# Output projection of three sixteen-head attention stages: compact activations by transfer, or padded weights and no transfer

**Profile.** One profiled execution on the slowest core, in us unless ns is written; L12 is line 12 of the kernel. 1 busy time (PEld: TensorE's weight loads), 2 busy tenths in 40 slices (PEclk: granted clock), 3 DMA queues, 4 the chain that ended last, 5 costly groups with the idle time before them and its releaser, 6 DMA issues. The chain is left out here.

```text
span 3090.2 us, 37073 instructions
## 1 busy us (share of the span) xinstructions
PE 2275.9 (74%) x13354; PEld 1486.1 (48%) x13361; DVE 1718.2 (56%) x4380; ACT 973.0 (31%) x1717; POOL 823.0 (27%) x770
## 2 busy tenths in 40 slices
PE   6877699888877755676787674667676677677886
PEld 3544388735534432462454333556565556434332
DVE  3753300157645656336574765577776677427486
ACT  0133122210340312222024461344444444324343
POOL 1000200130001007451000005766666666203000
PEclk9989599999988967897799886888888888889898
DMA  7200335337007134544300105211111121100000
GB/s 184 66 21 0 109 140 194 126 81 178 14 16 195 28 152 149 179 147 156 62 10 20 68 36 136 52 49 49 51 40 49 44 53 47 45 29 1 0 0 27
DMA packets 126825, 232.15 MB, mean 75 GB/s; under 512 B 38777, under 2 KB 76537, under 8 KB 122560
## 3 DMA queue, kind: packets, MB, share of 16 engines
q1 hardware_dynamic: 73552, 125.12, 14.3%
q0 software_dynamic: 51952, 100.65, 10.9%
q10 hardware_dynamic: 1152, 4.19, 0.3%
HBM read 245.59 MB, written 66.72 MB: 101 GB/s over the span
## 5 line engine op out<-in xcount | busy, mean ns | idle before, releaser
L2935 POOL DMA_INDIRECT L2f_G<-in_L2f_table,L2f_idx x512 | 532.0, 1039 | 276.7 <-issue 159.9
L2992 PE MATMUL psum<-L2f_G,L2f_diag 128*128 128x256 f32 x768 | 258.8, 505 | 261.0 <-ACT L2f_diag L3122 142.2
L2992 PEld LDWEIGHTS psum<-L2f_G,L2f_diag 128*128 128x128 f32 x768 | 192.4, 258 | 320.8 <-ACT L2f_diag L3122 156.2
L3256 DVE CUSTOM_DVE_ANT_0 L2f_junk<-L2f_G,L2f_X 128x256 bf16<-128x256 f32 x512 | 183.4, 421 | 17.5 <-remote 8.4
L2392 POOL DMA_INDIRECT picks_x<-L1f_rows,L1f_put x64 | 71.4, 1116 | 239.4 <-ACT L1f_rows L2482 220.2
L3122 ACT ACTIVATE L2f_diag<-const,L2f_actd 128x128 f32<-128x128 f32 x400 | 123.8, 388 | 26.6 <-DVE L2f_actd L3270 13.5
L1165 PE MATMUL psum<-constb 128*128 128x256 bf16 x512 | 91.2, 283 | 44.0 <-PEq L977 9.3
L2969 PE MATMUL psum<-xT,L2f_mw 128*128 128x256 f32 x512 | 122.8, 384 | 0.0
L1651 PE MATMUL psum<-L0f_xeT,L0f_we 128*128 128x256 f32 x480 | 109.0, 386 | 0.9 <-DVE L0f_xeT L1686 0.9
L1664 PE MATMUL psum<-L0f_we,L0f_h 128*128 128x256 f32 x480 | 106.1, 379 | 0.0
L1338 ACT ACTIVATE L1a_PT<-psum 128x1536 f32<-128x1536 f32 x32 | 46.4, 1451 | 187.6 <-PE psum L1308 187.6
(11 more groups left out here) (663 smaller groups left out, 5012.7 us busy)
## 6 DMA issues: line engine op xcount, KB each, us to landing
L1f_we<-in_L1f_w SPq DMA_DIRECT2D x32, 384.0 KB, 13.2
picks_x<-zeros SPq DMA_DIRECT2D x16, 544.0 KB, 8.8
L1f_xe<-picks_x SPq DMA_DIRECT2D x32, 272.0 KB
picks_y<-zeros SPq DMA_DIRECT2D x16, 512.0 KB, 6.3
L2f_G<-in_L2f_table,L2f_idx POOLq DMA_INDIRECT x512
slots_x<-zeros POOLq DMA_DIRECT2D x8, 512.0 KB, 7.6
L1f_wb<-in_L2x_w SPq DMA_DIRECT2D x1, 4096.0 KB
L1f_g<-picks_y ACTq DMA_DIRECT2D x8, 512.0 KB, 12.8
```

The lines of the kernel that those rows point to most:

```text
L2935: nc.gpsimd.indirect_dma_start(out=G[:, h, k, :], out_offset=None, in_=ins["L2f_table"], in_offset=bass.IndirectOffsetOnAxis(ap=IDX[:, t, ...
L2992: mm = nc.tensor.matmul(ps[:, MIX + t % 2, 0:D], diag[:, i % 2, k, :], row[:, D:2 * D], start=(h == 0 and k == 0), stop=(h == HEADS - 1 an ...
L3256: e = VE.tensor_tensor_reduce(out=junk[:, k, :], in0=row[:, 0:D], in1=X[:, t % 3, :], scale=1.0, scalar=0.0, op0=ALU.mult, op1=ALU.add, ac ...
```

**Starting point.**

| what | value |
|---|---|
| device time, median of 3 | 3104.82 us |
| the profiled execution: its own time, its span | 3092.02 us, 3090.2 us |
| TensorE busy | 2275.9 us (74%) |
| TensorE weight load busy | 1486.1 us (48%) |
| VectorE busy | 1718.2 us (56%) |
| ScalarE busy | 973.0 us (31%) |
| GpSimd busy | 823.0 us (27%) |
| granted TensorE clock, mean | 0.863 |
| output projection matmuls, each of L1a, L1x, L2a | 32 instructions, median 592 ns |
| transfers AT to ATc in L1a | 128, 1.8 us from issue to landing (median) |

**Reference program.**

```python
# L1_attn: causal, rotary, no bias        (L1a in the kernel)
Q, K = rope(x @ qw), rope(x @ kw); V = x @ vw            # 16 heads x 16
attn = softmax(Q K^T / 4, causal) V
return merged(attn) @ ow

# L1_xattn: 120 context keys, biases      (L1x)
return merged(softmax(q k^T / 4) v) @ w_o + b_o

# L2_attn: causal, keys and values from a latent of 64, biases   (L2a)
return merged(softmax(q k^T / 4, causal) v) @ Wo + bo
```

**Modification.** The output weights are laid out with 32 rows a head, 16 of weights and 16 of zeros, so they have four blocks of 128 rows instead of two. The projection multiplies them with AT itself, over four blocks. The copies to ATc and the waits on them are gone in the three stages; the stage L0a (`mix`) keeps both. The code blocks stay as they are. The centring of the output weights, on VectorE at the start of each stage, runs over four blocks of 256 columns instead of two. The packed weights of each stage are 512 columns longer.

```diff
-    "L1a": columns(... ("wo", 2 * 256)),
+    "L1a": columns(... ("wo", 4 * 256)),          # the same in L1x and L2a
...
-            mid = sb("mid", [P, DH + 1], F32, part) if not mix else None
+            mid = sb("mid", [P, G4 + 1], F32, part) if not mix else None
...
-                        centre(nc, link, w["wo"], DH, mid, ...)
+                        centre(nc, link, w["wo"], G4, mid, ...)
...
-        ATc = sb("ATc", [P, DH, T])
+        ATc = sb("ATc", [P, DH, T]) if mix else None
...
-                @block.sync
-                def _(sp):
-                    for u, (x, g) in enumerate(units):
-                        cols = slice(x * outw, (x + 1) * outw)
-                        sp.wait_ge(s["at_done"].sem, s["at_done"].at(u + 1))
-                        for h in range(4 * g, 4 * g + 4):
-                            sp.dma_start(ATc[compact_rows(h), h // 8, cols], AT[padded_rows(h), g, cols]) \
-                                .then_inc(s[f"laid_a{u // per_chunk}"].sem, 16)
+                if mix:
+                    (the same block.sync and block.gpsimd, for L0a alone)
...
-                        for k in range(NCH if mix else n + 1):
-                            pe.wait_ge(s[f"laid_a{k}"].sem, s[f"laid_a{k}"].at(64 * per_chunk))
+                        if mix:
+                            for k in range(NCH):
+                                pe.wait_ge(s[f"laid_a{k}"].sem, s[f"laid_a{k}"].at(64 * per_chunk))
+                        groups = DH if mix else G4
                         for o in range(DH):
-                            for g in range(DH):
+                            for g in range(groups):
...
-                                    src = ATc[:, g, n * CH:(n + 1) * CH]
+                                    src = AT[:, g, n * CH:(n + 1) * CH]
                                 mm = nc.tensor.matmul(ps[:, 4 + 2 * (n % 2) + o, :], w["wo"][:, g * D + o * P:g * D + o * P + P],
-                                                      src, start=(g == 0), stop=(g == DH - 1))
+                                                      src, start=(g == 0), stop=(g == groups - 1))
...
+def _head_rows(a):
+    out = np.zeros((HEADS, HP, a.shape[1]), a.dtype)
+    out[:, :HD] = a.reshape(HEADS, HD, a.shape[1])
+    return _rows(out.reshape(HEADS * HP, a.shape[1]))
...
-                       wv=_rows(g("vw")), wo=_rows(g("ow")))
+                       wv=_rows(g("vw")), wo=_head_rows(g("ow")))      # the same in L1x and L2a
```

More of the change, by code:

```diff
@@ L68 @@
     "L1a": columns(("wq", 2 * 256), ("wqs", 2 * 256), ("wk", 2 * 256), ("wks", 2 * 256), ("wv", 2 * 256),
-                   ("wo", 2 * 256)),
-    "L1x": columns(("wq", 2 * 256), ("wk", 2 * 256), ("wv", 2 * 256), ("wo", 2 * 256),
+                   ("wo", 4 * 256)),
+    "L1x": columns(("wq", 2 * 256), ("wk", 2 * 256), ("wv", 2 * 256), ("wo", 4 * 256),
                    ("bq", 2), ("bk", 2), ("bv", 256), ("bo", 2), ("bow", 256)),
-    "L2a": columns(("wq", 2 * 256), ("wkd", 2 * 128), ("bkd", 2), ("wk", 256), ("wv", 256), ("wo", 2 * 256),
+    "L2a": columns(("wq", 2 * 256), ("wkd", 2 * 128), ("bkd", 2), ("wk", 256), ("wv", 256), ("wo", 4 * 256),
                    ("bq", 2), ("bk", 2), ("bv", 256), ("bo", 2), ("bow", 256)),
@@ L1097, in _ @@
                         link = Chain(dve, s["dve_chain"])
-                        centre(nc, link, w["wo"], DH, mid, w["bo"] if out_bias else None, w["bow"] if out_bias else None)
+                        centre(nc, link, w["wo"], G4, mid, w["bo"] if out_bias else None, w["bow"] if out_bias else None)
                         s["dve_chain"].base += link.n
@@ L1276, in heads_stage, with _ @@
             with nc.Block() as block:
-                @block.sync
-                def _(sp):
-                    for u, (x, g) in enumerate(units):
-                        cols = slice(x * outw, (x + 1) * outw)
-                        sp.wait_ge(s["at_done"].sem, s["at_done"].at(u + 1))
-                        for h in range(4 * g, 4 * g + 4):
[L1283 to L1287, removed]
+                if mix:
+                    @block.sync
+                    def _(sp):
+                        for u, (x, g) in enumerate(units):
+                            cols = slice(x * outw, (x + 1) * outw)
+                            sp.wait_ge(s["at_done"].sem, s["at_done"].at(u + 1))
+                            for h in range(4 * g, 4 * g + 4):
+                                sp.dma_start(ATc[compact_rows(h), h // 8, cols], AT[padded_rows(h), g, cols])\
+                                    .then_inc(s[f"laid_a{u // per_chunk}"].sem, 16)
+                    @block.gpsimd
+                    def _(pool):
                         c.fill_slots(pool)
@@ L1407, in heads_stage @@
             s["out_ready"].base += NCH
-            for n in range(NCH):
-                s[f"laid_a{n}"].base += 64 * per_chunk
+            if mix:
+                for n in range(NCH):
+                    s[f"laid_a{n}"].base += 64 * per_chunk
 def moe_top1_stage(nc, c, ins):
@@ L3618, in layout @@
     f["w_L1a"] = _pack("L1a", wq=_rows(g("qw")), wqs=_rows(g("qw")[:, swap]), wk=_rows(g("kw")), wks=_rows(g("kw")[:, swap]),
-                       wv=_rows(g("vw")), wo=_rows(g("ow")))
+                       wv=_rows(g("vw")), wo=_head_rows(g("ow")))
     g = lambda n: v["L1_xattn_" + n]
     f["w_L1x"] = _pack("L1x", wq=_rows(g("w_q")), wk=_rows(g("w_k")), wv=_rows(g("w_v")),
-                       wo=_rows(g("w_o")), bq=_col(g("b_q")), bk=_col(g("b_k")),
+                       wo=_head_rows(g("w_o")), bq=_col(g("b_q")), bk=_col(g("b_k")),
                        bv=_wide(g("b_v")), bo=_col(g("b_o")), bow=_wide(g("b_o")))
@@ L3625, in layout @@
     f["w_L2a"] = _pack("L2a", wq=_rows(g("Wq")), wkd=_rows(g("Wkd")), bkd=g("bkd").reshape(2, 64).T,
-                       wk=g("Wku")[:, :D], wv=g("Wku")[:, D:], wo=_rows(g("Wo")),
+                       wk=g("Wku")[:, :D], wv=g("Wku")[:, D:], wo=_head_rows(g("Wo")),
                        bq=_col(g("bq")), bk=_col(g("bku")[:D]), bv=_wide(g("bku")[D:]),
```

**Effect.** New time over old: 1.0063, so slower.

The changed kernel took 3118.98 us (median of 22 runs, 3105.9 to 3138.86), the kernel before in the same comparison 3100.8 us (22 runs, 3082.53 to 3116.54). The ratio is 1.0063, 95% interval 1.0043 to 1.0083: slower by 13 to 26 us. (A ratio here is estimated from all the runs and need not be the quotient of the two medians.) Single executions of one kernel differ by a little over 1%, so the two profiled executions (3090.2 and 3103.8 us) are compared stretch by stretch and not by their ends.

A forecast was written before the change was run, and what follows sets the result against it. The prediction took the projection to be bound by TensorE, with matmuls and weight loads back to back. Its sum was 3104.8 + 41.3 - 20 = 3126 us; it forecast 3125 us, 3114 to 3133, with chance 0.85 of slower.

The forecast's parts named there:

- The added matmuls: Output projection in L1a, L1x, L2a: 16 more matmuls a stage, 32 instructions at 0.43 us, 13.8 us each, 41.3 in all.
- The wait for the transfers: Between attention and projection: gaps of 11.4, 3.6, 10.7 us less 1.9 each return 9.5 + 1.7 + 8.8 = 20 us.
- The step on the clock: Projection start: slow first instructions (0.86 us against 0.43) stay slow, since TensorE still idles some 3.5 us before them.
- The tail and the centring: After the last projection the tail stays; centring twice the columns adds about 1 us a stage where VectorE has slack.
- The rival: Attention: sync queue's reads slow units; a tenth faster returns 21 us, time 3104. Chances: within 0.3% 0.12, faster 0.03.

**Why the prediction came true, and which terms of its sum were off.**

The measured outcome, slower by a few tenths of a per cent, has one main cause: the 16 matmuls that each of three projections gained. With four padded blocks and all transfers kept in place, the kernel took 3143.3 us against 3102.28, ratio 1.0133 (1.0097 to 1.0169), 41 us. What the removed transfers give back is less: with the transfers gone and no added matmuls (so that the projection leaves half of the heads out) it took 3076.58 us, ratio 0.9895 (0.9854 to 0.9936), and the three stretches between VectorE's last transpose of the attention (the last turned value) and the stage's last normalized x were 89.35 us instead of 119.10. With both, the changed kernel has 130.85 us in these stretches, 11.75 more than before. So the direction is shown by whole times, and the size of the net cost by the stretches.

- **The added matmuls cost their full count.** The prediction said 32 instructions at 0.43 us a stage on an engine without gaps, 41.3 us in all, with the half-zero rows saving nothing. That held: with the transfers kept, each of the three stretches grew by 13.8 to 15.9 us (the 15.9 holds 1.7 us of transfers that ended later), and from the first sum with the residual to the last it is 24.03 us in the changed kernel and 13.73 before in all three stages, 10.3 us for 24 instructions; the other eight come before the first sum. And the loads of the padded blocks follow one another at 0.43 us like those of the full ones. The Trainium skill, "TensorE: Matmul & The Clock Gate", section "Why this matters for your kernels", says that a single matmul over 32 rows takes as long as one over 128. No run here has the projection over fewer rows; what the runs show is the neighbouring case, 128 rows of which half hold zeros, at 0.43 us like full ones.
- **The wait for the transfers was rightly found, and its return was put too low.** The prediction read 11.4, 3.6 and 10.7 us between the last turned value and the projection and kept back an estimated 1.9 us a stage for the end of one code block and the start of the next. The changed kernel shows 0.3 us there (883.61 to 883.93, 1075.20 to 1075.52, 1674.89 to 1675.20). So 24.7 us came back and not 20.
- **The step on the clock failed.** The prediction let TensorE idle some 3.5 us between attention and projection, and for that reason expected the projection's slow first instructions to stay slow, so that its sum has no term for them. It idled 1.88 us in L1a and L2a and 2.65 us in L1x. From the first projection matmul to VectorE's first sum the kernel before took 5.86, 6.02 and 6.42 us; the changed one took 7.14, 8.84 and 7.15 us with 8 more loads, which are 3.44 us each at the full pace. That is 18.3 against 23.1 - 10.3 = 12.8 us: 5.5 us came back at the start of the projections, from intervals of 0.43 us (2.4 GHz) in place of 0.86 us (1.2 GHz), nearly all of it in L1a and L2a.
- **The tail and the centring added next to nothing, as said.** From the start of VectorE's last sum with the residual to the stage's last x it is 11.23, 11.68 and 10.97 us before in L1a, L1x and L2a, and 11.82, 10.98 and 11.83 after: 0.75 us more in all, in both directions, and well inside what this tail does anyway (10.67 to 12.66 over all profiled executions). The longer weights with the centring over four blocks, and nothing else, gave a ratio of 0.9988 (0.9964 to 1.0011), though VectorE's two steps over the weights took 1.1 us longer.
- **The rival, slower attention units because of the transfers' reads, is refuted.** The attention of L1a, from VectorE's first use of its tiles to the start of its last transpose, took 83.2 us with the transfers and 83.1 without, L1x 50.5 and 50.7, L2a 83.1 and 83.0. A tenth of it would have been 8 us.

With these sizes the sum is 41.3 - 24.7 - 5.5 + 0.75 = 11.85 us, against 11.75 in the stretches, where the forecast had 21. So the forecast of 3125 us came nearer to the measured 3118.98 than its sum had earned, and that was in part luck: two returns, 4.7 and 5.5 us, were missed, and the first comparison came out at 18 us (13 to 26), above what the stretches hold. A second measurement of the same change, on another set of runs, gave 1.0018 (0.9991 to 1.0045), some 6 us (3 less to 14 more). The two ratios differ by 0.0045, more than their intervals easily allow. A cost outside the stretches was looked for, in the longer weights with their centring and in the stages changed one part at a time, and not found: changing L1a and L2a alone gave 0.9988 and L1x alone 1.0007, both a little below what the stretches say. So the 12 us rest on the stretches; the whole times bear them out only to within some 8 us either way, and whether a few microseconds lie elsewhere, and why the two measurements differ, stays open.

The three stages don't share the loss alike. In L1a and L2a 13.8 us of matmuls meet 13.3 and 13.1 us of returned wait and clock, and their stretches grew by 1.0 and 1.6 us; in L1x the queue of transfers had slack and caught up after every delay, so only 3.2 us of wait and 0.6 of clock came back, and its stretch grew by 9.1 us (what these figures leave open is the part behind the last sum: 0.6 us more in L1a, 0.9 more in L2a, 0.7 less in L1x). With L1x left as it was, the kernel took 3100.16 us, ratio 0.9988 (0.9965 to 1.0011), level with the kernel before.

**What to carry to other kernels.**

Where transfers repack data for a matmul, price both ends: the wait that they leave at the end of the stage (the number of issues times the time of one, less the compute that they run beside) against the matmuls that reading the padded layout adds. Zero rows are paid like full ones. The wait depends on whether the issuing queue has slack against the producer. Here a unit's four issues took 2.5 us. Where a unit also took 2.5, every long issue stayed as delay (2.7 us a unit on average), and 11 us were left at the end; where a unit took 2.9, the delays were made up, and 3.6 us were left, nearly all of them the last unit's own issues. So such a change is decided stage by stage. When a wait goes away, look also at the clock of the matmuls behind it, which here gave back 5.5 us beside the 24.7 of the wait itself.

**What the runs showed of the hardware that was not expected.**

- One small transfer (16 partitions) takes 0.59 us of issuing at the median and 0.63 from one to the next; with eight long issues of 1.07 to 1.94 us among them, 128 took 87.7 us. That, and not the 1.8 us from issue to landing, set the wait: in L1a the projection began at 898.39 and the last transfer landed at 898.9.
- From VectorE's last result of the attention's code block to TensorE's first matmul of the next it is 0.31 to 0.32 us, in all three stages and in every profiled execution without transfers there.
- The same idle time doesn't fix the clock behind it. In the changed kernel TensorE idled 1.88 us before L2a's projection in two executions; in one the second load came at the pace of 2.4 GHz, in the other the first ones ran at that of 1.2 GHz, and VectorE's first sum came 1.4 us later. Before L1x's projection it idled 2.65 us in four executions without transfers there; in three the first loads came at 2.4 GHz and four behind them at 1.2, in the fourth they came at 1.2 GHz from the first one on. The Trainium skill, "TensorE: Matmul & The Clock Gate", section "Part 1: The HAM clock gate", says that the number of matmuls at the lower clock varies from run to run of the same kernel; these executions agree. After 5.89 us and more of idle, in all three stages of the kernel before, the first loads were slow.
